# Cross-attention and eight experts on one core: last expert in row halves, other Silu units, low products last, value split beside the units

**Trace summary.** The page is one execution under the profiler, slowest core; times in us unless marked ns, Lnnn a source line. Parts: engine busy times, 40 slices in busy tenths (PEclk is TensorE's granted clock), DMA queues, the critical chain, the costliest instruction groups (busy, mean ns, idle before and its releaser), DMA issues.

```text
span 358.1 us, 6153 instructions
## 1 busy us (share of the span) xinstructions
PE 329.0 (92%) x2088; PEld 172.8 (48%) x2088; DVE 266.9 (75%) x453; ACT 244.6 (68%) x443; POOL 242.8 (68%) x272
## 2 busy tenths in 40 slices
PE   7898788997999789989999999999999999999993
PEld 6667533453544334545555445455554444444441
DVE  6996585978987977886767778776759677767662
ACT  4695683799879376569766665689864866565661
POOL 8798486679786475569795675469686655556562
PEclk9999998999999999999999999999999999999998
DMA  3994210000002200000002200000000000000000
GB/s 82 320 348 121 60 29 0 2 0 0 2 14 40 60 2 0 29 4 0 2 12 50 51 1 2 30 2 0 2 1 2 0 1 31 0 1 2 0 1 29
DMA packets 14867, 11.93 MB, mean 33 GB/s; under 512 B 3826, under 2 KB 12788, under 8 KB 14836
## 3 DMA queue, kind: packets, MB, share of 16 engines
q1 hardware_dynamic: 14836, 11.54, 11.6%
HBM read 7.74 MB, written 1.05 MB: 25 GB/s over the span
## 4 chain that ended last, share of the span: by engine, by line
PE 51%; DVE 15%; POOL 13%; ACT 11%; issue 8%; SPq 1%; DMA 1%; POOLq 0%; DVEq 0%; ACTq 0%
PE ps L1029 15%; PE ps L1031 14%; PE ps L1030 14%; POOL hl L410 5%; DVE gated L794 4%; ACT hh L569 3%; ACT sg L563 2%; DVE h L798 2%; PE ps L905 2%; DVE nmax L665 2%; DVE w L708 1%; ACT w L511 1%; PE ps L896 1%; POOL p_lo L316 1%; ACT prob L489 1%
## 5 line engine op out<-in xcount | busy, mean ns | idle before, releaser
L410 POOL TENSOR_TENSOR hl<-h,hh 128x512 f16<-128x512 f32 x128 | 149.3, 1169 | 95.9 <-ACT hh L569 95.5
L794 DVE SCALAR_TENSOR_TENSOR gated<-sg,ps 128x512 f32<-128x512 f32 x117 | 80.1, 685 | 47.0 <-ACT sg L563 45.8
L563 ACT ACTIVATE sg<-ps,fac 128x512 f32<-128x512 f32 x117 | 80.0, 684 | 47.8 <-PE ps L1031 47.3
L1029 PE MATMUL ps<-xh,w 128*128 128x512 f16 x256 | 97.7, 382 | 3.9 <-DVE gated L794 1.9
L1031 PE MATMUL ps<-xh,w 128*128 128x512 f16 x256 | 97.5, 381 | 0.0
L1030 PE MATMUL ps<-xl,w 128*128 128x512 f16 x256 | 97.5, 381 | 0.0
L798 DVE SCALAR_TENSOR_TENSOR h<-ps,gated 128x512 f32<-128x512 f32 x117 | 81.0, 692 | 12.5 <-DVE gated L794 0.5
L569 ACT CAST hh<-h 128x512 f16<-128x512 f32 x128 | 78.3, 612 | 10.3 <-DVE h L798 8.1
L1029 PE MATMUL ps<-hh,w 128*128 128x512 f16 x128 | 49.0, 383 | 6.1 <-POOL hl L410 6.1
L1031 PE MATMUL ps<-hh,w 128*128 128x512 f16 x128 | 48.8, 381 | 0.0
L1030 PE MATMUL ps<-hl,w 128*128 128x512 f16 x128 | 48.7, 380 | 0.0
(11 more groups left out here) (142 smaller groups left out, 378.6 us busy)
## 6 DMA issues: line engine op xcount, KB each, us to landing
w<-in_L_ffn_Wg SPq DMA_DIRECT2D x4, 512.0 KB, 8.6
w<-in_L_ffn_Wu SPq DMA_DIRECT2D x4, 512.0 KB, 8.8
w<-in_L_ffn_Wd SPq DMA_DIRECT2D x4, 512.0 KB, 9.9
q_op<-q_hi SPq DMA_DIRECT2D x24, 64.0 KB, 2.0
out_rows<-y_sb SPq DMA_DIRECT2D x4, 256.0 KB, 2.1
x_sb<-in_x SPq DMA_DIRECT2D x3, 256.0 KB, 7.3
q_op<-q_lo SPq DMA_DIRECT2D x12, 64.0 KB, 2.0
k_op<-k_rows SPq DMA_DIRECT2D x24, 16.0 KB
```

The costliest lines, as they stand in the source:

```text
L410: pool.tensor_tensor(hl[i % 4][:, :], h32[:, i % 4, :], hh[i % 4][:, :], ALU.subtract).then_inc(s_hl, 1)
L563: nc.scalar.activation(sg[i % 2][:, :], ps[:, u % 2, :], ACT.Tanh, scale=fac[:, 0:1]).then_inc(s_sg, 1)
L794: nc.vector.scalar_tensor_tensor(out=gated[i % 2][:, :], in0=sg[i % 2][:, :], scalar=1.0, in1=ps[:, u % 2, :], op0=ALU.add, op1=ALU.mult). ...
L1029: nc.tensor.matmul(dst, w16[:, m, e, cols], hi, start=start, stop=False)
```

**Old kernel.**

| | before |
|---|---|
| median of 3 runs | 359.77 us (359.67 to 359.79) |
| profiled execution, its time / its span | 359.93 us / 358.1 us |
| busy: PE, DVE, ACT, POOL | 329.0, 266.9, 244.6, 242.8 us |
| share of the chain that ended last: PE, DVE, POOL, ACT | 51%, 15%, 13%, 11% |
| PE busy in 50 to 56 us | 2.91 of 6 us, 14 matmuls |
| PE busy in 217 to 290 us | 72.05 of 73 us |
| one hl (POOL), gated (DVE), sg with Tanh (ACT), hh (ACT) | 1.169, 0.685, 0.684, 0.612 us |

**Reference program.**

```python
x = x + _L0_xattn_ref(_layernorm(x), ctx, ctx, Wq, bq, Wk, bk, Wv, bv, Wo, bo)
x = x + _L0_ffn_ref(_layernorm(x), Wg, Wu, Wd)
# experts: x (2048, 128), Wg and Wu (8, 128, 512), Wd (8, 512, 128), float32
def expert_step(acc, w):
    wg, wu, wd = w
    h = jax.nn.silu(x @ wg) * (x @ wu)
    return (acc + h @ wd, None)
```

**Change tried.** Five parts.

- The last expert's four units of the last chunk become eight of 256 rows, the first four for rows 0 to 255, and the output of each half is finished and stored by itself. The very last low part is made by VectorE.
- Silu is used in units 0 to 10, 21 to 41 and 84 to 131; Tanh stays where the attention's Exp pieces run and between.
- Each of the three products issues its two products with the high part of the moving operand first, and down waits for hl only before the third.
- The split of the values of sequences 2 to 7 in three parts, which GpSimd did ahead of the units, goes in eight pieces behind the low parts of units 0 to 7, and the addition of bo behind them.
- The order ahead of the units changes: project(1) and the weights' norms come earlier on TensorE, query_low(1) later on VectorE, and the normalised rows of sequence 1 move from ScalarE to VectorE.

```diff
+        LAST_BANK = (SC_BANK, SH_BANK)
-        SILU = OFF[0][0] + 9
+        SILU = ((0, OFF[0][0] + 9), (OFF[0][1] + 13, UN + OFF[1][0] + 9), (2 * UN + OFF[2][1] + 13, NC * UN + FT))
+        NS = NC * UN + FT
+        def half(i):
+            if i < NC * UN - FT:
+                return slice(0, CH)
+            return slice(0, LQ) if i < NC * UN else slice(LQ, CH)
...
GpSimd
-            for h in range(2):
-                key_operand(CB, h)
-            root2(0)
-            for h in range(2):
-                key_operand(CB + 1, h)
+            for b in range(CB, 2 * CB):
+                for h in range(2):
+                    key_operand(b, h)
             root2(1)
-            for j in range(2):
-                pool.wait_ge(s_vsb, j + 3)
-                for a in range(2):
-                    value_parts(1, CB, B, j, a)
-            pool.wait_ge(s_v3, 8)
-            add_bo(1)
...
                     if c + k > 0:
                         low(c * UN + k - 1)
+                    if c == 0 and 1 <= k < 9:
+                        j, a = (k - 1) // 4, (k - 1) // 2 % 2
+                        pool.wait_ge(s_vsb, j + 3)
+                        pool.wait_ge(s_hl, k)
+                        if k % 2 == 1:
+                            value_high(1, CB, B, j, a)
+                            pool.wait_ge(s_vr, 4 + k // 2 + 1)
+                        else:
+                            value_low(1, CB, B, j, a)
+                            pool.wait_ge(s_v3, 4 + k // 2)
...
+                    if c == 0 and k == 9:
+                        add_bo(1)
...
ScalarE
+            for i in range(NC * UN, NS):
+                if i == NS - 1:
+                    last_y_out(0)
+                gate(i, i % FT)
+                high(i - 1)
+            high(NS - 1)
+            last_y_out(1)
...
VectorE
             norm_out(1)
-            query_low(1)
             weight_norms()
             residual(1)
             norm2(1)
+            query_low(1)
             weight_norms_all()
             rows_low(0)
             factors()
+            second_rows2()
...
+            for i in range(NC * UN, NS):
+                hidden(i, i % FT)
+                if i == NC * UN + 1:
+                    y_add(NC - 1)
+            last_low()
+            for n in range(CB):
+                last_y_add(n)
...
TensorE
-            for m in range(2):
+            for m in range(3):
                 weight_gram(3, m)
             queries(1)
-            weight_gram(3, 2)
+            project(1)
+            weight_norms_T()
             rows2_T(0)
...
             mm.then_inc(s_v_ps, 1)
-            project(1)
-            weight_norms_T()
-            warm(4, 0)
...
-            def three(dst, m, e, cols, hi, lo, start, stop):
-                nc.tensor.matmul(dst, w16[:, m, e, cols], hi, start=start, stop=False)
-                nc.tensor.matmul(dst, w16[:, m, e, cols], lo, start=False, stop=False)
-                return nc.tensor.matmul(dst, w16[:, 3 + m, e, cols], hi, start=False, stop=stop)
+            def high_products(dst, m, e, cols, hi, start):
+                nc.tensor.matmul(dst, w16[:, m, e, cols], hi, start=start, stop=False)
+                nc.tensor.matmul(dst, w16[:, 3 + m, e, cols], hi, start=False, stop=False)
+            def low_product(dst, m, e, cols, lo, stop):
+                return nc.tensor.matmul(dst, w16[:, m, e, cols], lo, start=False, stop=stop)
...
-                pe.wait_ge(s_hl, i + 1)
-                three(ps[:, Y_BANK, :], 2, e, slice(P * u, P * u + P), hh[i % 4][:, :], hl[i % 4][:, :],
-                      i % UN == 0, i % UN == UN - 1).then_inc(s_d, 1)
+                pe.wait_ge(s_hh, i + 1)
+                high_products(ps[:, bank, rows], 2, e, cols, hh[i % 4][:, rows], i == first)
+                if i == NS - 1:
+                    pe.wait_ge(s_hl_last, 1)
+                else:
+                    pe.wait_ge(s_hl, i + 1)
+                low_product(ps[:, bank, rows], 2, e, cols, hl[i % 4][:, rows], i == last).then_inc(s_d, 1)
...
+            for i in range(NC * UN, NS):
+                gate_up(i, NC - 1, E - 1, i % FT)
+                if i == NC * UN + 1:
+                    rows_back(NC - 1)
+                down(i - 3)
+            down(NS - 3)
+            last_rows_back(0)
+            down(NS - 2)
+            down(NS - 1)
+            last_rows_back(1)
```

More of the change, by code:

```diff
@@ L144, in build, with n_down, with_silu, n_tanh @@
         QC_BANK = (None, 1, SH_BANK, SH_BANK)
+        LAST_BANK = (SC_BANK, SH_BANK)
         OFF = ((2, 8),) + ((1, 7),) * (NC - 1)
         LAST = 21
-        SILU = OFF[0][0] + 9
+        SILU = ((0, OFF[0][0] + 9), (OFF[0][1] + 13, UN + OFF[1][0] + 9), (2 * UN + OFF[2][1] + 13, NC * UN + FT))
[4 more added lines that the diff above has]
+            return slice(0, LQ) if i < NC * UN else slice(LQ, CH)
+        def n_down(i):
+            if i >= NC * UN:
+                return NC * UN, NS - 1, Y_BANK
+            if i >= NC * UN - FT:
+                return NC * UN - FT, NC * UN - 1, S_BANK[1]
+            c = i // UN
+            return c * UN, min(c * UN + UN, NC * UN - FT) - 1, Y_BANK
         def pieces(c, k):
             return [(CB * c + CB + n, k - OFF[c][n]) for n in range(CB) if c + 1 < NC and 0 <= k - OFF[c][n] <= LAST]
+        def with_silu(i):
+            return any(lo <= i < hi for lo, hi in SILU)
+        def n_tanh(i):
+            return sum(not with_silu(n) for n in range(i))
         def n_max(b, r):
@@ L267, in _ @@
                     store(c - 2)
[L268 to L271, removed]
+            store(NC - 2)
+            for n in range(CB):
+                sp.wait_ge(s_y, NC + n + 1)
+                sp.dma_start(out_view[:, NT // T - CB + n], y_sb[(NC - 1) % 2][:, LQ * n:LQ * n + LQ].rearrange("p (t d) -> p t d", t=T)).then_inc(s_out[(NC - 1) % 2], 16)
+            sp.wait_ge(s_out[0], 16 * NC // 2)
+            sp.wait_ge(s_out[1], 16 * NC // 2 + 16)
         @block.gpsimd
@@ L283, in root @@
             def root(lo, hi, n):
+                if lo >= 4:
+                    pool.wait_ge(s_mv, hi)
+                    pool.tensor_scalar(vare[:, lo:hi], mv[:, lo:hi, 1], EPS, None, ALU.add).then_inc(s_ve, 1)
                 pool.wait_ge(s_ve, n)
@@ L335, in value_block, with value_high @@
                 return tile[LK * j:LK * j + LK, b0:b1, :, :].rearrange("p b (g a) c -> p (b g) a c", a=2)[:, :, a, c0:c0 + DH]
-            def value_parts(h, b0, b1, j, a):
+            def value_high(h, b0, b1, j, a):
                 n, c0 = 4 * h + 2 * j + a, 16 * a + DH * j
@@ L344, in value_parts, with value_low @@
                                    value_block(v_part[0], b0, b1, j, a, c0), ALU.subtract).then_inc(s_vr, 1)
+            def value_low(h, b0, b1, j, a):
+                n, c0 = 4 * h + 2 * j + a, 16 * a + DH * j
                 pool.wait_ge(s_vr, n + 1)
@@ L384, in _ @@
                 for a in range(2):
-                    value_parts(0, 0, CB, j, a)
+                    value_high(0, 0, CB, j, a)
+                    value_low(0, 0, CB, j, a)
             pool.wait_ge(s_v3, 4)
@@ L393, in _ @@
                 prob_low(1, r)
+            root2(0)
             pool.wait_ge(s_kl, R)
[L395 to L406 removed]
+            for b in range(CB, 2 * CB):
+                for h in range(2):
+                    key_operand(b, h)
+            root2(1)
             def low(i):
+                cols = half(i)
                 pool.wait_ge(s_hh, i + 1)
[L410 removed]
+                pool.tensor_tensor(hl[i % 4][:, cols], h32[:, i % 4, cols], hh[i % 4][:, cols], ALU.subtract).then_inc(s_hl, 1)
             for c in range(NC):
@@ L425, in _ @@
                             add_bo(c + 2)
-            low(NC * UN - 1)
+            for i in range(NC * UN - 1, NS - 1):
+                low(i)
         @block.scalar
@@ L540, in _ @@
             rows_high(0)
+            act.wait_ge(s_table, 1)
+            nc.scalar.activation(silu_c[:, :], half_c[:, :], ACT.Silu).then_inc(s_table, 1)
             for j in range(2):
                 values_copy(j)
-            act.wait_ge(s_table, 1)
-            nc.scalar.activation(silu_c[:, :], half_c[:, :], ACT.Silu).then_inc(s_table, 1)
-            rows2(1)
             act.wait_ge(s_ws, 1)
@@ L553, in gate @@
             def gate(i, u):
+                cols = half(i)
                 act.wait_ge(s_g, i + 1)
                 if i >= 2:
-                    if i - 2 < SILU:
+                    if with_silu(i - 2):
                         act.wait_ge(s_h, i - 1)
                     else:
-                        act.wait_ge(s_m, i - 1 - SILU)
-                if i < SILU:
-                    nc.scalar.activation(sg[i % 2][:, :], ps[:, u % 2, :], ACT.Silu, scale=fac[:, 7:8]).then_inc(s_sg, 1)
+                        act.wait_ge(s_m, n_tanh(i - 1))
+                if with_silu(i):
+                    nc.scalar.activation(sg[i % 2][:, cols], ps[:, u % 2, cols], ACT.Silu, scale=fac[:, 7:8]).then_inc(s_sg, 1)
```

(113 more changed lines are left out.)

4 lines of the change are left out of this document (2 added, 2 removed).

**Predicted.** The prediction took the path to wait for GpSimd at the units' start, then TensorE for low parts and gated, then the end chain: 359.8 - 2 - 2.5 - 1.5 = 353.8 us, stated as 353.5, range 349.5 to 356.5 us.

**Effect.** The edit saved 3.1% of the run time.

The changed kernel takes 348.65 us (347.25 to 348.72, 4 runs) beside 359.72 us of the kernel before (358.50 to 359.79): 11.1 us less, a ratio of 0.9691 (95% interval 0.9659 to 0.9723).

A forecast was written before the change was run, and what follows sets the result against it.

The forecast's parts named there:

- the first term: Start of the expert units: moving the values' split beside them, with the earlier project(1), saves 2 us of 5.
- the second: From 70 us on: Silu, high products first and three more table loads together save 2.5 us.
- the third: End of the run: halves shorten yT, transposes, sum and the chain before them, 1.5 us net.
- I count 2.5 us: From 70 us on: net saving from TensorE's waits of 3.6 us for low parts and 1.9 us for gated.
- the table loads: Three more loads of 1.28 us each go to ScalarE, mostly beside TensorE's work.
- I keep 2 us of the 5, with the earlier project(1) in it: Start of the units: 2 us gained, since split and bo sum, about 11.2 us, still stand between low parts.
- GpSimd would need 21 us for units that last 22: First units: eight low parts of about 1.15 us plus split and bo sum take GpSimd some 21 us.
- the warning that it might fall behind: Units 1 to 9: GpSimd falls behind, giving back 2 us; with other costs about 361 us; chance of slower 0.04.
- TensorE loses neither the halt nor the slow stretch: Start of the units: the first low part goes ahead, sparing a halt of about 3 us and the slow stretch.
- 1.5 us net: End: about 0.3 us on each of three steps and 1.5 us before them, against 0.67 us more transposes and later TensorE work.

**Why the prediction was wrong.**

It said 353.5 us, in 349.5 to 356.5, for a gain of some 6 us made of three terms; measured were 348.65 us and 11.1 us. The direction was right, the sum about half as large as the gain. Below, the lead at a unit is how much earlier it starts on ScalarE than in the kernel before, each in its profiled execution. By it the first term (2 us, the start of the units) came out at 4.6 us by unit 25, the second (2.5 us, all units behind) at 6.4 us from there to unit 123, and the third (1.5 us, the end) at 1.6 us.

**Main cause of the outcome: Silu in place of Tanh in units 21 to 41.** The kernel before with that alone took 355.1 us beside 360.0 us: 5 us of the 11. There VectorE was busy almost without a gap (5.75 of 6 us from 115 to 121 us, while TensorE issued 21 matmuls), with the weights' low parts and two sequences' attention on top of gated and h. Silu takes gated, 0.68 us a unit, from it, and TensorE issues 29 matmuls in that window instead of 21.

**The step that failed: "I count 2.5 us" for Silu, the new product order and the table loads together.** By the traces it is 5.0 us for Silu in units 21 to 41, 0.9 us for the order, and at most about 0.6 us for Silu from unit 84 to 123 (1.0 us of lead comes in units 85 to 95, of which the order accounts for 0.35; no run took late Silu out). The term was sized from two rows of TensorE's waits, 3.6 us for low parts and 1.9 us for gated. But a VectorE that is behind makes TensorE wait under other names too: for w 1.6 us, for nmax 1.5 us, for r_sum 1.3 us among the waits from 70 us on, all made by VectorE, 6.3 us with gated. With Silu in 21 to 41 alone, gated, w and r_sum together fell to 2.2 us and the wait for nmax was gone, 4.1 us less, while the waits for low parts were 3.9 us and so no shorter. The size was to be had from all rows that VectorE's lateness made, not from the one that names gated.

**The step "I keep 2 us of the 5, with the earlier project(1) in it", for the split of the values moved beside the units, was too small as well, and was two effects that get in each other's way.** Together they brought 4.4 us by unit 9. The new order of work ahead of the units alone, with the split of the values left ahead of them, brought 5.6 us: 2.5 us by unit 3, and 3.2 us more by unit 5, which are the halt for the first low part, 1.1 us instead of 2.6, and the slow stretch that is no longer there, 1.7 us. The move of the split alone, with the old order, brought 2.6 us. Both cut the same halt and remove the same slow stretch, so with the new order in place the move costs more than it gains: with the split put back ahead, the kernel took 346.4 us. The forecast that GpSimd would need 21 us for units that last 22, and the warning that it might fall behind, were right in kind and too mild: the low parts, the split and the addition of bo took from 46.68 to 71.72 us, 25 us. The split delays the maxima's low part, TensorE waits 1.7 us for it at unit 9, and by then 2.3 us of a lead of 6.7 us are gone.

**"TensorE loses neither the halt nor the slow stretch" was half right.** In the kernel before, nine matmuls and two small ones between them took 3.86 us from 55.48 us on, and the next eleven alike 2.19 us: the slow stretch cost 1.7 us.

```profile
56.00:62.00 6.00, 6.00 (x24) 2.93 (x23) 1.73 (x3) 2.35 (x5) 3.16 (x3) 0.74 0.00 0
```

(56 to 62 us: PE, PEld, DVE, ACT, POOL busy with counts, granted clock 0.74, DMA.) In the changed kernel and its five variants, with the old order ahead of the units or the new one, the clock is 1.00 there. But in two of these six traces a slow stretch of 1.6 us stood ahead of the first unit instead. Three of the changed kernel's four runs had a mean granted clock of 0.993 and took 1.4 us more than the fourth at 0.999. So the median keeps only part of it.

**The table loads: the mechanism was right.** In the changed kernel a load takes 1.28 us, at the first Silu behind the Exp pieces:

```profile
99.24 0.61 ACT L612 CAST hh<-h 128x512 f16<-128x512 f32 x1
99.87 1.28 ACT L603 ACT_TABLE_LOAD   x1
101.17 0.69 ACT L603 ACTIVATE sg<-ps,fac 128x512 f32<-128x512 f32 x1
```

Units 21 and 84 start 1.4 us late by it and units 22 and 85 are on time again; only the load behind unit 42, where Exp pieces wait, costs 0.8 to 0.9 us for good. The Trainium skill, ScalarE: Activation LUTs, section What ACT_TABLE_LOAD costs, states about 1283 ns for the load and about 1380 ns more for a drain. The first agrees with 1.28 us here; of the second nothing shows, as the load starts 0.02 us behind the cast before it and the whole delay is 1.4 us.

**The last expert in halves: "1.5 us net" fits what the end gained.** Behind unit 123's start the changed kernel needs 15.95 us and the one before 17.55 us (from the unit starts and the spans): 1.6 us. With the old order of the products 0.2 us of it was lost. No run undid the halves, or Silu in the last units, so the 1.5 us aren't shown to be theirs.

**The statistics cut in two, a sixth part of the change, was not in the prediction**, and rightly has no term: the wait of 1.5 us at unit 41 is removed by Silu as well, and without the cut nothing is lost at that unit while Silu stands there.

The pieces, by the traces: 5.0 (Silu in 21 to 41), 2.5 (order ahead of the units, by unit 3), 1.7 (slow stretch, in the profiled executions), 1.6 (the end), 0.9 (product order), at most 0.6 (late Silu), less 0.9 (values beside the units, 1.3 less the 0.4 us by which the two runs differed at 24 us). That is 10.8 us without late Silu and 11.4 with it. The halt for the first low part, 1.5 us shorter with the new order even where the split stays ahead, makes it 12.3 to 12.9. The two profiled executions differ by 12.6 us, or 13.1 with the changed one's late start (24.66 us against 24.13 for the same low part). So 0.2 to 0.8 us are left without a cause, and each piece is read from one execution.

**What to carry to other kernels.**

Where one engine has no idle time before its rows, size a relief of it by all the waits that it causes in the stretch, and not by the one that names the operation taken out: here 6.3 us beside 1.9, for a gain of 5. A block of work moved off the front and between small operations that release others has to be weighed against what it delays there; try it again after each change ahead of it, for the halt it was to fill may have gone. Two changes that remove the same wait pay once, and the second can then be a loss: the move of the split was worth 2.6 us without the new order ahead of it and cost about 1 us with it.

**What the runs showed of the hardware.**

- TensorE's lower clock (1.2 GHz, matmuls of 512 columns 0.43 us apart, against 2.4 GHz and 0.22 us) is chance in part. Two kernels with the same instructions up to the first unit had a mean granted clock of 0.76 (part of the stretch at the lower level) and 1.00 from 38 to 44 us, and their units lay 1.6 us apart from then on. In both, TensorE had done short transposes there with idle gaps of 0.45 and 1.11 us. In the kernel before, a slow stretch followed a halt of 2.6 us; none followed the halt of 1.7 us in the changed kernel, nor that of 1.1 us with the split put back ahead. The Trainium skill, TensorE: Matmul & The Clock Gate, Part 1 (The HAM clock gate), says of a kernel's start that the same kernel can see a different number of slow matmuls from run to run; here the same shows some 40 us in.
- The weights' low part on VectorE (two operands of 512 columns from SBUF) took 0.74 or 0.75 us in the changed kernel where GpSimd did nothing beside it (three times, 41 to 45 us), often 1.12 or 1.13 us beside one of GpSimd's low parts, and 1.81 us at the longest, beside the addition of bo and a normalisation (70.47 us). Its mean rose from 1.038 us before to 1.140 us after. Likewise a low part of GpSimd took 1.60 us instead of 1.16 in the kernel before (from 55.30 us). The Trainium skill, GPSIMD Engine Reference, section Specifications, notes that GpSimd shares its SBUF interface with VectorE and contends with instructions of two SBUF inputs; the numbers fit that, and no run here took one of the two away.
